# Cross-attention softmax: denominators summed over the partitions by GpSimd and inverted as 512 columns, in place of TensorE transposes

## The chip, the cores and the metric

The kernel runs on one core of one Trainium2 chip. The metric is the device time of one execution in microseconds (us). Engines are named as in the profile: PE (TensorE, matrix products) with PEld (its weight loads), DVE (VectorE), ACT (ScalarE), POOL (GpSimd) and SP (SyncE, which issues the transfers). A name with a q (POOLq, PEq) is the sequencer of that engine.

## What is computed

The reference is one layer of a perceiver on `x` (8 batches, 64 queries, 512 features): a cross-attention to `ctx_1024` (8 batches, 1601 keys, 512 features) with 16 heads of 64, then a self-attention, then a feed-forward block with quantised weights. The change is in the cross-attention alone:

```python
q = (xn @ w_q).reshape(B, SQ, NUM_HEADS, DIM_HEAD)
kv = context @ w_kv
...
scores = jnp.einsum('bqhd,bkhd->bhqk', q * SCALE, k)
attn = jax.nn.softmax(scores, axis=-1)
out = jnp.einsum('bhqk,bkhd->bqhd', attn, v).reshape(B, SQ, INNER)
```

A softmax divides each exponential by the sum of the exponentials over the keys. These sums are the denominators.

## The kernel before

The program has four stages: `prologue` (queries, absorbed with the key weights, so that the context itself serves as keys), `attention`, `self_attention` and `ffn`. `attention` takes most of the time. Its work is cut into 16 units (`UNITS`), one for each half batch: 512 columns (8 heads by 64 queries, `HALF`) against 1601 keys. A unit has 13 tiles (`KT`) of 128 keys, the last of 65, so there are 208 tiles. Keys lie on the partitions and the 512 (head, query) pairs on the free axis. The kernel writes fp32 operands as a high and a low part and forms each product from three matmuls (lines 98 to 100).

The order of the work is written out by hand as slots, one for each tile g, in `pe_slot`, `act_slot`, `dve_slot` and `sp_slot`. Each engine runs its own list of slots in order, and semaphores tie the lists together. In slot g PE forms the scores of tile g + 17 (`t_scores`, 12 matmuls), turns a tile of the context where one is due (`t_tr`, line 692) and then multiplies the exponentials of tile g with the context (`t_pv`, 12 matmuls into banks 4 to 7). ACT copies scores out of PSUM (line 532), exponentiates tile g + 2 (line 543) and rounds to the high part (line 550). DVE subtracts the running maximum (line 602), forms the low parts (lines 609, 615, 621, 576) and keeps the maximum (line 590).

POOL has one task in this stage: `g_sum` (line 682) adds the exponentials of the 13 tiles into `acc`, 12 additions of 128x512 in each unit, and waits for the exponential of its tile each time. Afterwards `acc` holds 128 partial sums for each of the 512 columns, one on each partition. Once in the program, between two of these additions, POOL also runs a PARTITION_ALL_REDUCE of two columns (line 1108).

At the end of a unit, in the last slot of its 13, the partial sums become reciprocals on all partitions in five steps:

1. `t_den_rows` (line 729): PE turns `acc` with four 128x128 transposes into bank 3 (`MISC`).
2. `v_den` (lines 626, 628, 630): DVE sums each row (now 4 per partition), takes 4 reciprocals per partition, and spreads each over 128 columns back into `acc`.
3. `t_den_cols` (line 735): PE turns this back with four transposes.
4. `a_rec` (line 569): ACT copies the result to `rec` in the next slot.
5. `v_out` (line 639): DVE, first in the next slot, multiplies banks 4 to 7 by `rec` into `ostage`, from where `store_sums` writes it to DRAM.

The first product of the next unit that writes bank 4 + c waits until `v_out` has read that bank (`s_o` in `t_pv`). Bank 3 is shared with the same kind of turning for the maxima (`t_max_rows`, `t_max_cols`, `a_max`). After the last unit DVE runs `cross_dve`: three `piece_low` (line 988), then the `v_out` of unit 15, then further pieces; POOL's additions are followed by `cross_pool`.

Of the kernel before, what the change touches and what calls it, by code (L numbers as in the profile page):

```python
# [23 lines left out]
F32 = mybir.dt.float32  # L24
F32R = mybir.dt.float32r
BF16 = mybir.dt.bfloat16
ALU = mybir.AluOpType
ACT = mybir.ActivationFunctionType
AX = mybir.AxisListType
# [103 lines left out]
def build(nc, A):  # L133
    with ExitStack() as ctx:
# [17 lines left out]
        for name, shape, dt in (  # L152
# [19 lines left out]
                ("ostage", [P, C, HALF], F32),  # L172
                ("w_out", [P, 2, D], BF16)):
            M[name] = mem.put(name, shape, dt)
# [268 lines left out]
def attention(nc, A, sem, mem, M, banks, dram):  # L443
    ident = M["ident"]
    scores, p_hi, p_lo, ct_hi, ct_lo, rawt = (M[n] for n in ("scores", "p_hi", "p_lo", "ct_hi", "ct_lo", "rawt"))
    aq_hi, aq_lo, aq_raw, nat_hi, nat_lo, nat_raw = (M[n] for n in ("aq_hi", "aq_lo", "aq_raw", "nat_hi", "nat_lo", "nat_raw"))
    mx, mb, acc, rec, col, ostage = (M[n] for n in ("mx", "mb", "acc", "rec", "col", "ostage"))
    absorbed_dram, sums_dram = dram["absorbed"], dram["sums"]
# [9 lines left out]
    s_sum = sem("sum_step")  # L458
    s_dt, s_dcol, s_drec, s_drep = sem("sum_transposed"), sem("sum_column"), sem("sum_inverted"), sem("sum_repeated")
    s_db, s_rec = sem("sum_broadcast"), sem("inverse_copied")  # L460
    s_nhi, s_nlo = sem("nat_hi_ready"), sem("nat_lo_ready")
# [102 lines left out]

    def a_rec(act, u):
        act.wait_ge(s_db, u + 1)
        if u:
            act.wait_ge(s_o, C * u)
        act.activation(rec[:, :], banks[MISC], ACT.Copy).then_inc(s_rec, 1)


    def v_ct(dve, m):
# [51 lines left out]
    def v_den(dve, u):  # L624
        dve.wait_ge(s_dt, u + 1)
        dve.tensor_reduce(col[:, 2, :], banks[MISC].rearrange("p (j n) -> p j n", j=4), AX.X, ALU.add).then_inc(s_dcol, 1)
        dve.wait_ge(s_dcol, u + 1)
        dve.reciprocal(col[:, 3, :], col[:, 2, :]).then_inc(s_drec, 1)
        dve.wait_ge(s_drec, u + 1)
        dve.tensor_copy(acc[:, u % 2, :].rearrange("p (j n) -> p j n", j=4),  # L630
                        col[:, 3, :].unsqueeze(2).to_broadcast([P, 4, P])).then_inc(s_drep, 1)

# [38 lines left out]
    def g_sum(pool, n):  # L671
        u, k = n // KT, n % KT
        r = kr(k)
        pool.wait_ge(s_exp, n + 1)
        if k == 1:
            if u >= 2:
                pool.wait_ge(s_db, u - 1)
            before = scores[:, (n - 1) % SCORES, :]
        else:
            pool.wait_ge(s_sum, (KT - 1) * u + k - 1)  # L680
            before = acc[0:r, u % 2, :]
        pool.tensor_tensor(acc[0:r, u % 2, :], scores[0:r, n % SCORES, :], before, ALU.add).then_inc(s_sum, 1)  # L682
# [26 lines left out]
    def t_max_rows(pe, u):  # L709
        pe.wait_ge(s_mx, (KT - 1) * (u + 1))  # L710
        if u >= 2:
            pe.wait_ge(s_rec, u - 1)
        for j in range(4):
            ins = pe.transpose(banks[MISC][:, j * P:(j + 1) * P], mx[:, j * P:(j + 1) * P], ident[:, :])
        ins.then_inc(s_mt, 1)

    def t_max_cols(pe, u):
# [3 lines left out]
        ins.then_inc(s_mb, 1)  # L721

    def t_den_rows(pe, u):
        pe.wait_ge(s_sum, (KT - 1) * (u + 1))
        pe.wait_ge(s_mb_out, min(u + 2, UNITS))
        if u == UNITS - 1:
            pe.wait_ge(s_rec, u)
        for j in range(4):
            ins = pe.transpose(banks[MISC][:, j * P:(j + 1) * P], acc[:, u % 2, j * P:(j + 1) * P], ident[:, :])
        ins.then_inc(s_dt, 1)  # L730

    def t_den_cols(pe, u):
        pe.wait_ge(s_drep, u + 1)
        for j in range(4):
            ins = pe.transpose(banks[MISC][:, j * P:(j + 1) * P], acc[:, u % 2, j * P:(j + 1) * P], ident[:, :])
        ins.then_inc(s_db, 1)

    def t_pv(pe, n):
        u, k = n // KT, n % KT
        r, s = kr(k), n % NATS  # L740
        pe.wait_ge(s_plo, n + 1)
        pe.wait_ge(s_nlo, n + 1)
        for c in range(C):
            if k == 0 and u:
                pe.wait_ge(s_o, C * (u - 1) + c + 1)
            w = slice(c * P, (c + 1) * P)
            ins = split3(pe.matmul, banks[4 + c], nat_hi[0:r, s, w], nat_lo[0:r, s, w],
                         p_hi[0:r, n % PTILES, :], p_lo[0:r, n % PTILES, :], k == 0, k == KT - 1)
        ins.then_inc(s_pv, 1)


# [14 lines left out]
    def pe_slot(pe, g):  # L766
# [5 lines left out]
        if n % KT == 0 and 0 < n <= TILES:  # L772
            t_max_rows(pe, n // KT - 1)
        if g >= 0 and g % KT == KT - 1:
            t_den_rows(pe, g // KT)
        if g >= 0:
            t_pv(pe, g)
        if n % KT == 0 and 0 < n <= TILES:
            t_max_cols(pe, n // KT - 1)
        if g >= 0 and g % KT == KT - 1:  # L780
            t_den_cols(pe, g // KT)

    def act_slot(act, g):
        n = g + AHEAD
        if n % KT == 1 and KT < n <= TILES + 1:
            a_max(act, n // KT - 1)
        if g > 0 and g % KT == 0:
            a_rec(act, g // KT - 1)
        if exists(g + 2):
# [177 lines left out]
    def cross_act(act):  # L967
        for n in range(EARLY):
            piece_high(act, n)
        act_slot(act, TILES)  # L970
        act.wait_ge(s_gate, 32)
# [96 lines left out]
    with nc.Block() as block:  # L1068
# [33 lines left out]
        def _(pool):  # L1102
            for n in range(TILES):
                if n % KT:
                    g_sum(pool, n)
                if n == WSCALE_TILE:
                    pool.wait_ge(s_wamax, 1)
# [567 lines left out]
```

## Time and profile before

| | |
|---|---|
| median of 3 runs | 1570.5 us (1565.8 to 1571.09) |
| the profiled execution, its own time | 1566.15 us |
| the profiled execution, span of the trace | 1564.2 us |
| PE busy | 1453.2 us, 93% of the span |
| PEld busy | 1159.9 us, 74% |
| DVE busy | 1084.7 us, 69% |
| ACT busy | 728.0 us, 47% |
| POOL busy | 348.0 us, 22% |
| mean granted clock of TensorE | 0.969 of full speed |

Busy time is the time in which an engine has an instruction of its own running. PE's ends are modelled, so its share says that it had work, not that it ran at its peak. The span has several stages, and a share over all of it is a mean over them. Idle time of an engine that does not set the end costs nothing. In the answers below an idle time in brackets stands behind an instruction with the event that ended it; "issue" means that the profile shows nothing that the engine waited for.

### The profile page before, as it was taken

The page shows a single profiled execution, that of the slowest core. Times are in us where ns is not written, and L with a number is a line of the kernel's source. Part 1 is how long each engine was busy: PE and PEld are TensorE (multiplying, and loading weights), DVE is VectorE, ACT ScalarE, POOL GpSimd, SP SyncE. Part 2 cuts the span into 40 slices and gives each one's busy share as a digit, 9 for nine tenths or more (in the row PEclk, how much of TensorE's full clock was granted, in tenths as well). Part 3 has the DMA queues.
Part 4 walks back from the last instruction along what each step waited for, and adds up shares of the span by engine and source line. Part 5 has one row for each costly group of instructions (what it writes and reads, how often), then busy time and mean ns, then how long its engine had stood idle before and what let it go on. Part 6 is the DMA issues. An engine that isn't in the chain of part 4 may idle for free. (4 is left out here: it accounts for less than half of the span.)

```text
span 1564.2 us, 19703 instructions
## 1 busy us (share of the span) xinstructions
PE 1453.2 (93%) x6882; PEld 1159.9 (74%) x6882; DVE 1084.7 (69%) x1541; ACT 728.0 (47%) x1256; POOL 348.0 (22%) x317
## 2 busy tenths in 40 slices
PE   4989999999999999999999999999999988887458
PEld 4877888888888888888888888888888866665333
DVE  6534767676767676777677766767676767794976
ACT  3433444444444444444444444444444344664645
POOL 3320212121212121222121212121212122241520
PEclk9999999999999999999999999999999998999658
DMA  4762333233324333342334233414341333785000
GB/s 167 214 205 91 108 125 105 78 125 108 112 72 131 118 98 100 119 130 93 111 122 138 85 114 112 152 65 130 117 141 48 114 138 99 276 270 126 0 1 27
DMA packets 144690, 183.30 MB, mean 117 GB/s; under 512 B 11448, under 2 KB 81592, under 8 KB 144592
## 3 DMA queue, kind: packets, MB, share of 16 engines
q1 hardware_dynamic: 141904, 179.42, 35.1%
q0 software_dynamic: 2688, 2.62, 1.0%
q8 instruction: 56, 0.92, 0.2%
q14 instruction: 42, 0.34, 0.1%
HBM read 147.92 MB, written 36.70 MB: 118 GB/s over the span
## 5 line engine op out<-in xcount | busy, mean ns | idle before, releaser
L609 DVE TENSOR_TENSOR p_lo<-scores,p_hi 128x512 fp32r<-128x512 f32 (+1 forms) x208 | 272.1, 1308 | 275.4 <-ACT p_hi L550 275.4
L682 POOL TENSOR_TENSOR acc<-scores,acc 128x512 f32<-128x512 f32 (+1 forms) x176 | 229.4, 1303 | 794.1 <-ACT scores L543 794.0
L98 PE MATMUL psum<-p_hi,nat_hi 128*128 128x512 f32 (+1 forms) x832 | 337.7, 406 | 11.6 <-DVE p_lo L609 10.0
L543 ACT ACTIVATE scores<-scores 128x512 f32<-128x512 f32 (+1 forms) x208 | 131.3, 631 | 454.4 <-DVE scores L602 454.3
L98 PE MATMUL psum<-aq_hi,ct_hi 128*128 128x512 f32 (+1 forms) x832 | 329.3, 396 | 0.0
L100 PE MATMUL psum<-p_hi,nat_lo 128*128 128x512 f32 (+1 forms) x832 | 327.3, 393 | 0.0
L99 PE MATMUL psum<-p_lo,nat_hi 128*128 128x512 f32 (+1 forms) x832 | 326.3, 392 | 0.0
L100 PE MATMUL psum<-aq_hi,ct_lo 128*128 128x512 f32 (+1 forms) x832 | 325.8, 392 | 0.0
L99 PE MATMUL psum<-aq_lo,ct_hi 128*128 128x512 f32 (+1 forms) x832 | 325.2, 391 | 0.0
L98 PEld LDWEIGHTS psum<-p_hi,nat_hi 128*128 128x128 f32 (+1 forms) x832 | 157.8, 190 | 45.9 <-DVE p_lo L609 14.6
L100 PEld LDWEIGHTS psum<-p_hi,nat_lo 128*128 128x128 f32 (+1 forms) x832 | 157.3, 189 | 34.5
L532 ACT ACTIVATE scores<-psum 128x512 f32<-128x512 f32 (+1 forms) x208 | 122.2, 588 | 126.0 <-PE psum L100 124.9
L100 PEld LDWEIGHTS psum<-aq_hi,ct_lo 128*128 128x128 f32 (+1 forms) x832 | 153.4, 184 | 37.1
L99 PEld LDWEIGHTS psum<-p_lo,nat_hi 128*128 128x128 f32 (+1 forms) x832 | 158.0, 190 | 29.5
L99 PEld LDWEIGHTS psum<-aq_lo,ct_hi 128*128 128x128 f32 (+1 forms) x832 | 153.6, 185 | 35.4
L98 PEld LDWEIGHTS psum<-aq_hi,ct_hi 128*128 128x128 f32 (+1 forms) x832 | 153.6, 185 | 34.2
L590 DVE TENSOR_TENSOR mx<-scores,mx 128x512 f32<-128x512 f32 (+1 forms) x176 | 120.3, 683 | 44.1 <-ACT scores L532 44.1
L615 DVE TENSOR_TENSOR nat_lo<-nat_raw,nat_hi 128x512 fp32r<-128x512 f32 (+1 forms) x208 | 142.2, 684 | 1.2 <-ACT nat_hi L557 1.2
L602 DVE TENSOR_TENSOR scores<-scores,mb 128x512 f32<-128x512 f32 (+1 forms) x208 | 141.7, 681 | 0.0
L557 ACT ACTIVATE nat_hi<-nat_raw 128x512 fp32r<-128x512 f32 (+1 forms) x208 | 128.2, 616 | 0.0
L550 ACT ACTIVATE p_hi<-scores 128x512 fp32r<-128x512 f32 (+1 forms) x208 | 128.1, 616 | 0.0
L576 DVE TENSOR_TENSOR ct_lo<-psum,ct_hi 128x512 fp32r<-128x512 f32 (+1 forms) x104 | 68.7, 661 | 9.7 <-ACT ct_hi L521 9.7
(201 smaller groups left out, 1482.8 us busy)
## 6 DMA issues: line engine op xcount, KB each, us to landing
nat_raw<-in_ctx SPq DMA_DIRECT2D x192, 256.0 KB
rawt<-in_ctx SPq DMA_DIRECT2D x96, 256.0 KB
aq_raw<-in_L_ffn_w SPq DMA_DIRECT2D x64, 256.0 KB, 3.3
ctx_sums<-ostage SPq DMA_DIRECT2D x16, 1024.0 KB, 6.4
sums_raw<-ctx_sums SPq DMA_DIRECT2D x32, 512.0 KB, 7.2
absorbed_q<-stage SPq DMA_DIRECT2D x32, 448.0 KB, 4.3
aq_raw<-absorbed_q SPq DMA_DIRECT2D x56, 256.0 KB, 3.1
w_quantised<-w_out SPq DMA_DIRECT2D x32, 128.0 KB, 3.0
```

Of the source, the lines that this page charges most:

```text
L98: mm(out, wh, xh, start=first, stop=False)
L99: mm(out, wh, xl, start=False, stop=False)
L100: return mm(out, wl, xh, start=False, stop=last)
L532: act.activation(scores[0:r, n % SCORES, :], banks[n % 2][0:r, :], ACT.Copy).then_inc(s_out, 1)
L543: act.activation(scores[0:r, n % SCORES, :], scores[0:r, n % SCORES, :], ACT.Exp).then_inc(s_exp, 1)
L550: act.activation(p_hi[0:r, n % PTILES, :], scores[0:r, n % SCORES, :], ACT.Copy).then_inc(s_phi, 1)
L557: act.activation(nat_hi[0:r, n % NATS, :], nat_raw[0:r, n % NATS, :], ACT.Copy).then_inc(s_nhi, 1)
L590: dve.tensor_tensor(mx[0:r, :], scores[0:r, n % SCORES, :], before, ALU.max).then_inc(s_mx, 1)
L602: dve.tensor_tensor(scores[0:r, n % SCORES, :], scores[0:r, n % SCORES, :], mb[0:r, :], ALU.subtract).then_inc(s_sub, 1)
L609: dve.tensor_tensor(p_lo[0:r, n % PTILES, :], scores[0:r, n % SCORES, :], p_hi[0:r, n % PTILES, :], ALU.subtract).then_inc(s_plo, 1)
L615: dve.tensor_tensor(nat_lo[0:r, n % NATS, :], nat_raw[0:r, n % NATS, :], nat_hi[0:r, n % NATS, :], ALU.subtract).then_inc(s_nlo, 1)
L682: pool.tensor_tensor(acc[0:r, u % 2, :], scores[0:r, n % SCORES, :], before, ALU.add).then_inc(s_sum, 1)
```

## The change

The two groups of transposes, the sum over rows, the spreading and ACT's copy go. In their place POOL runs one PARTITION_ALL_REDUCE of 128x512 behind the last addition of each unit (`g_den`), which leaves the sum over all 128 partitions on every partition in a new buffer `den`; DVE then takes the reciprocal of all 512 columns in one instruction straight into `rec`. `v_out` stays as it is. Bank 3 no longer serves the denominators, so PE's waits for that go too.

```diff
     def v_den(dve, u):
-        dve.wait_ge(s_dt, u + 1)
-        dve.tensor_reduce(col[:, 2, :], banks[MISC].rearrange("p (j n) -> p j n", j=4), AX.X, ALU.add).then_inc(s_dcol, 1)
-        dve.wait_ge(s_dcol, u + 1)
-        dve.reciprocal(col[:, 3, :], col[:, 2, :]).then_inc(s_drec, 1)
-        dve.wait_ge(s_drec, u + 1)
-        dve.tensor_copy(acc[:, u % 2, :].rearrange("p (j n) -> p j n", j=4),
-                        col[:, 3, :].unsqueeze(2).to_broadcast([P, 4, P])).then_inc(s_drep, 1)
+        dve.wait_ge(s_den, u + 1)
+        if u:
+            dve.wait_ge(s_o, C * u)
+        dve.reciprocal(rec[:, :], den[:, :]).then_inc(s_rec, 1)
...
     def t_max_rows(pe, u):
         pe.wait_ge(s_mx, (KT - 1) * (u + 1))
-        if u >= 2:
-            pe.wait_ge(s_rec, u - 1)
...
-    def t_den_rows(pe, u):
...
-    def t_den_cols(pe, u):
...
+    def g_den(pool, u):
+        pool.wait_ge(s_sum, (KT - 1) * (u + 1))
+        if u:
+            pool.wait_ge(s_rec, u)
+        pool.partition_all_reduce(den[:, :], acc[:, u % 2, :], P, bass.bass_isa.ReduceOp.add).then_inc(s_den, 1)
...
     def act_slot(act, g):
...
-        if g > 0 and g % KT == 0:
-            a_rec(act, g // KT - 1)
...
             for n in range(TILES):
                 if n % KT:
                     g_sum(pool, n)
+                if n % KT == KT - 1:
+                    g_den(pool, n // KT)
```

POOL's list is the first place where instructions move. These are the additions of the first unit and the start of the second, before and then with the change. ISA ahead of a named row is the sequencer's MODIFY_POOL_CONFIG.

```order
L682 TENSOR_TENSOR acc<-scores 128x512
L682 TENSOR_TENSOR acc<-scores,acc 128x512 x10
L682 TENSOR_TENSOR acc<-scores,acc 65x512
L682 TENSOR_TENSOR acc<-scores 128x512
L682 TENSOR_TENSOR acc<-scores,acc 128x512 x10
```

```order
L671 TENSOR_TENSOR acc<-scores 128x512
L671 TENSOR_TENSOR acc<-scores,acc 128x512 x10
L671 TENSOR_TENSOR acc<-scores,acc 65x512
L728 ISA
L728 ISA den<-acc 128x512
L671 ISA
L671 TENSOR_TENSOR acc<-scores 128x512
```

Between the last addition of a unit and the first of the next there are now a configuration of POOL, the all-reduce and a second configuration; all 16 units have them.

DVE's list is the second place: the end of the last slot of the first unit and the start of the next slot, before and then with the change.

```order
L621 TENSOR_TENSOR aq_lo<-aq_raw,aq_hi 128x512
L590 TENSOR_TENSOR mx<-scores,mx 128x512
L576 TENSOR_TENSOR ct_lo<-psum,ct_hi 128x512
L626 TENSOR_REDUCE col<-psum 128x4
L628 RECIPROCAL col<-col 128x4
L630 COPY acc<-col 128x512
L639 TENSOR_TENSOR ostage<-psum,rec 128x512 x4
L602 TENSOR_TENSOR scores<-scores,mb 128x512
```

```order
L613 TENSOR_TENSOR aq_lo<-aq_raw,aq_hi 128x512
L582 TENSOR_TENSOR mx<-scores,mx 128x512
L568 TENSOR_TENSOR ct_lo<-psum,ct_hi 128x512
L620 RECIPROCAL rec<-den 128x512
L628 TENSOR_TENSOR ostage<-psum,rec 128x512 x4
L594 TENSOR_TENSOR scores<-scores,mb 128x512
```

One reciprocal of 512 columns stands where three instructions stood, and `v_out` and the whole next slot are behind it.

The end of the stage is the third place: DVE's list around the last unit, before and then with the change.

```order
L609 TENSOR_TENSOR p_lo<-scores,p_hi 65x512
L626 TENSOR_REDUCE col<-psum 128x4
L628 RECIPROCAL col<-col 128x4
L630 COPY acc<-col 128x512
L988 TENSOR_TENSOR sums_lo_1253<-sums_raw_1238,sums_hi_1250 128x1024
```

```order
L601 TENSOR_TENSOR p_lo<-scores,p_hi 65x512
L620 RECIPROCAL rec<-den 128x512
L960 TENSOR_TENSOR sums_lo_1254<-sums_raw_1239,sums_hi_1251 128x1024
L960 TENSOR_TENSOR sums_lo_1255<-sums_raw_1240,sums_hi_1252 128x1024
L960 TENSOR_TENSOR sums_lo_1256<-sums_raw_1241,sums_hi_1253 128x1024
L628 TENSOR_TENSOR ostage<-psum,rec 128x512 x4
```

The pieces of the next stage (`piece_low`) stand behind the reciprocal of the last unit, as they stood behind the spreading before.

## Rows read from the trace of the kernel before

**Rows 1.** Windows: stretch, PE, PEld, DVE, ACT, POOL busy, granted clock, DMA.
```profile
500.00:800.00 300.00, 299.15 (x1399) 244.43 (x1398) 213.63 (x305) 136.79 (x254) 62.87 (x48) 1.00 0.33 109
```

**Rows 2.** Timeline, PE: end of unit 0 and the next slot (start, duration).
```profile
229.04 0.60 PE L692 MATMUL psum<-ident,rawt 128*128 128x128 f32 x4
229.47 0.60 PE L729 MATMUL psum<-ident,acc 128*128 128x128 f32 x4
229.83 0.48 PE L98 MATMUL psum<-p_hi,nat_hi 65*128 65x512 f32 x1
...
235.85 0.60 PE L692 MATMUL psum<-ident,rawt 128*128 128x128 f32 x4
236.21 0.48 PE L98 MATMUL psum<-p_hi,nat_hi 128*128 128x512 f32 x1
```

**Rows 3.** Timeline, POOL: last addition of units 0, 1, 14, 15; unit 1's first.
```profile
215.83 1.30 POOL L682 TENSOR_TENSOR acc<-scores,acc 65x512 f32<-65x512 f32 x1 [6.61 <-ACT scores L543]
226.59 1.29 POOL L682 TENSOR_TENSOR acc<-scores 128x512 f32<-128x512 f32 x1 [9.46 <-ACT scores L543]
...
293.57 1.29 POOL L682 TENSOR_TENSOR acc<-scores,acc 65x512 f32<-65x512 f32 x1 [6.30 <-ACT scores L543]
...
1275.94 1.29 POOL L682 TENSOR_TENSOR acc<-scores,acc 65x512 f32<-65x512 f32 x1 [4.15 <-ACT scores L543]
...
1334.55 1.29 POOL L682 TENSOR_TENSOR acc<-scores,acc 65x512 f32<-65x512 f32 x1 [2.50 <-ACT scores L543]
```

**Rows 4.** Timeline, POOL, DVE and ACT around the one all-reduce of the program.
```profile
657.47 1.30 POOL L682 TENSOR_TENSOR acc<-scores,acc 128x512 f32<-128x512 f32 x1 [4.57 <-ACT scores L543]
...
662.76 0.63 ACT L543 ACTIVATE scores<-scores 128x512 f32<-128x512 f32 x1 [1.47 <-DVE scores L602]
...
664.25 0.62 POOL L1108 PARTITION_ALL_REDUCE gmax<-amax  x1 [5.48 <-issue]
...
664.55 0.68 DVE L615 TENSOR_TENSOR nat_lo<-nat_raw,nat_hi 128x512 fp32r<-128x512 f32 x1
...
672.22 4.40 POOL L682 TENSOR_TENSOR acc<-scores,acc 128x512 f32<-128x512 f32 x2 [7.34 <-ACT scores L543]
```

**Rows 5.** Timeline, DVE: `v_den` and `v_out` at the ends of units 0, 1, 14.
```profile
227.06 1.37 DVE L609 TENSOR_TENSOR p_lo<-scores,p_hi 128x512 fp32r<-128x512 f32 x1 [1.22 <-ACT p_hi L550]
...
231.08 0.68 DVE L626 TENSOR_REDUCE col<-psum 128x4 f32<-128x512 f32 x1
...
233.99 2.48 DVE L639 TENSOR_TENSOR ostage<-psum,rec 128x512 f32<-128x512 f32 x4 [1.56 <-ACT rec L569]
...
307.26 0.68 DVE L626 TENSOR_REDUCE col<-psum 128x4 f32<-128x512 f32 x1
...
1285.20 0.68 DVE L626 TENSOR_REDUCE col<-psum 128x4 f32<-128x512 f32 x1
```

**Rows 6.** Groups by form, DVE: reciprocals of 4 and of 16 columns (busy, mean ns).
```profile
L628 DVE RECIPROCAL col<-col 128x4 f32<-128x4 f32 x16 | 2.9, 178 | 0.6
L1287 DVE RECIPROCAL att_small<-att_small 128x16 f32<-128x16 f32 x4 | 1.0, 253 | 0.1
```

**Rows 7.** Groups by form, POOL: a fill of one column.
```profile
L1666 POOL MEMSET const-float32-1.0<- 128x1 f32 x1 | 0.1, 98 | 0.0
```

**Rows 8.** Timeline, PE: two waits at the end of unit 14, and 9 matmuls after.
```profile
1286.61 1.09 PE L735 MATMUL psum<-ident,acc 128*128 128x128 f32 x4 [2.54 <-DVE acc L630]
1289.26 0.77 PE L98 MATMUL psum<-p_hi,nat_hi 128*128 128x512 f32 x1 [1.56 <-DVE ostage L639]
1289.83 0.63 PE L99 MATMUL psum<-p_lo,nat_hi 128*128 128x512 f32 x1
...
1293.24 0.52 PE L98 MATMUL psum<-p_hi,nat_hi 128*128 128x512 f32 x1
```

**Rows 9.** Timeline, DVE: end of unit 15 and the next stage's first pieces.
```profile
1339.94 0.69 DVE L626 TENSOR_REDUCE col<-psum 128x4 f32<-128x512 f32 x1 [2.35 <-PE psum L729]
...
1341.22 3.49 DVE L988 TENSOR_TENSOR sums_lo<-sums_raw,sums_hi 128x1024 fp32r<-128x1024 f32 x3
```

More of the change, by code:

```diff
@@ L172, in build @@
                 ("ostage", [P, C, HALF], F32),
-                ("w_out", [P, 2, D], BF16)):
+                ("w_out", [P, 2, D], BF16), ("den", [P, HALF], F32)):
             M[name] = mem.put(name, shape, dt)
@@ L446, in attention @@
     aq_hi, aq_lo, aq_raw, nat_hi, nat_lo, nat_raw = (M[n] for n in ("aq_hi", "aq_lo", "aq_raw", "nat_hi", "nat_lo", "nat_raw"))
-    mx, mb, acc, rec, col, ostage = (M[n] for n in ("mx", "mb", "acc", "rec", "col", "ostage"))
+    mx, mb, acc, rec, col, ostage, den = (M[n] for n in ("mx", "mb", "acc", "rec", "col", "ostage", "den"))
     absorbed_dram, sums_dram = dram["absorbed"], dram["sums"]
@@ L458, in attention @@
     s_sum = sem("sum_step")
-    s_dt, s_dcol, s_drec, s_drep = sem("sum_transposed"), sem("sum_column"), sem("sum_inverted"), sem("sum_repeated")
-    s_db, s_rec = sem("sum_broadcast"), sem("inverse_copied")
+    s_den, s_rec = sem("sum_over_keys_ready"), sem("sum_inverted")
     s_nhi, s_nlo = sem("nat_hi_ready"), sem("nat_lo_ready")
@@ L563, in a_aq @@
         act.activation(aq_hi[:, (v + 1) % 2, i, :], aq_raw[:, q % 2, :], ACT.Copy).then_inc(s_aq_hi, 1)
[L565 to L569, printed above, removed]
     def v_ct(dve, m):
@@ L676, in g_sum @@
             if u >= 2:
-                pool.wait_ge(s_db, u - 1)
+                pool.wait_ge(s_den, u - 1)
             before = scores[:, (n - 1) % SCORES, :]
@@ L721, in t_max_cols @@
         ins.then_inc(s_mb, 1)
-    def t_den_rows(pe, u):
[L724 to L730, printed above, removed]
-    def t_den_cols(pe, u):
[L733 to L736, printed above, removed]
     def t_pv(pe, n):
@@ L773, in pe_slot @@
             t_max_rows(pe, n // KT - 1)
-        if g >= 0 and g % KT == KT - 1:
-            t_den_rows(pe, g // KT)
         if g >= 0:
@@ L779, in pe_slot @@
             t_max_cols(pe, n // KT - 1)
-        if g >= 0 and g % KT == KT - 1:
-            t_den_cols(pe, g // KT)
     def act_slot(act, g):
@@ L969, in cross_act @@
             piece_high(act, n)
-        act_slot(act, TILES)
         act.wait_ge(s_gate, 32)
```

## The prediction

> **What bounds the kernel now.** I read the windows by stage first, then the timelines of PE, DVE and POOL at the end of a unit, then the groups by form for prices. In the attention stage PE is busy for 299.15 of 300 us at full granted clock [rows 1]. PE sets the time there, so only what shortens PE's list, or makes PE wait, counts. DVE has some 86 of those 300 us free and POOL 237, so work put on them is paid for only where it is late.
>
> **What the change removes.** Eight transposes per unit leave PE. From the context's turning to the product's first matmul it is 0.79 us with the group of line 729 between them, and 0.36 us one slot later without it [rows 2], so a group costs 0.43 us. The group of line 735 has the same shape and is priced alike: 0.87 us per unit. In units 0 to 13 PE is full, which gives 14 x 0.87 = **12.2 us**. In units 14 and 15 the product behind waits for something else anyway, and I count nothing. ACT's copy and DVE's row sum and spreading are off PE's path; their going gains nothing beyond this.
>
> **What it adds.** Around the one all-reduce there is now, POOL's list shows two gaps [rows 4]. The addition ends at 658.77 and the all-reduce starts at 664.25: 5.48 us of "issue", with the first configuration in it. The all-reduce ends at 664.87 and the next addition starts at 672.22, though the exponential that it is said to wait for had ended at 663.39: 7.35 us, with the second. I take 5.48 us ahead of each of the 16 all-reduces and 7.35 us behind.
>
> The reciprocal of 512 columns: 4 columns take 178 ns and 16 take 253 ns [rows 6], 6.25 ns a column, so 253 + 496 x 6.25 = 3.35 us. Its bounds are 0.7 us (an ordinary DVE pass, as L626 [rows 5]) and 8.1 us (512 / 16 x 253 ns).
>
> The all-reduce of 512 columns, called T, has no row. Below, it costs at least what an addition of 512 columns costs, 1.3 us [rows 3]. Above: two columns took 0.62 us; less the 98 ns of a one-column fill [rows 7] that is 0.26 us a column if the columns go one after the other, 134 us in all. No row is nearer to one end than to the other, since 0.62 us is either one passage over the partitions for both columns or two passages. I take the middle in ratio, **T = 13 us**, and keep both ends.
>
> **What of it is on the path.** In unit 0 the last addition ends at 217.13 [rows 3], so the all-reduce ends at 222.61 + T. DVE comes to `v_den` at 231.08 [rows 5]; until then it does not wait. From there the reciprocal and the first of four `v_out` take 3.35 + 0.7 us, to 235.2. The next unit's first product was at 236.21 [rows 2] and would now be ready 0.87 us earlier, at 235.3. So up to T = 231.08 - 222.61 = 8.5 us everything is hidden, and the longer reciprocal just fits; above that each us of T is a us of PE in that unit. DVE's next slot (maximum, low parts) is queued behind the waiting reciprocal, but its products are wanted a slot later, so it adds nothing. In unit 1, which has no context to turn, the last addition ends at 294.86 and `v_den` starts at 307.26: 6.9 us are hidden. The even units 0 to 12 repeat the first case and the odd ones up to 13 the second, 7 of each. (In unit 6 the all-reduce of two columns comes just ahead [rows 4] and leaves less; I count it like the others.) In unit 14 PE has only half of its work left per slot: the addition ends at 1277.23, `v_den` is at 1285.20 [rows 5], and 2.5 us are hidden. In unit 15 nothing is: the addition ends at 1335.84, the reciprocal ends at 1335.84 + 5.48 + T + 3.35 = 1344.7 + T, and the three pieces that the next stage starts from, at 1341.22 before [rows 9], stand behind it, as do `v_out` and the store that the next stage loads again. That unit loses 3.5 + T.
>
> POOL's next additions start 7.35 us behind the all-reduce. The copy of scores that reuses a buffer (line 531's wait) wants the first of them two slots, some 12 us, after it was due at 226.59 [rows 3]. At T = 13 that addition is done at 244.3, 5 us past this, but ACT's list is then late by as much, since DVE is. I count nothing for it.
>
> **Clock.** In unit 14 PE waits 2.54 and 1.56 us, and the 9 matmuls from 1289.83 to 1293.24 start 0.43 us apart [rows 8]. That is the lower of the two levels, 1.2 instead of 2.4 GHz; at the higher they would be 0.21 us apart, so it costs some 2 us. A wait of 4 to 8 us per unit should do the same each time: 15 x 2 = 30 us.
>
> **The sum** at T = 13: even units 7 x 4.5 = 32; odd 7 x 6.1 = 43; unit 14 10.5; unit 15 16.5; clock 30; removed -12.2; together +120 us. On the profiled execution's 1566.15 us that is **1686 us**. The median of the runs shown is 4 us higher and moves nothing here.
>
> **Rivals.**
>
> *The all-reduce is short and hidden* (not slower). It streams its columns, T is 1.3 to 7 us. For: 512 columns on POOL elsewhere take 1.3 us [rows 3], and 0.62 us for two may be a fixed passage. Then -12.2 and unit 15's 3.5 + T remain: at 1.3 us -7.3 (1559), at 4 us -3 with 1.7 in unit 14 (1563), at 7 us +4 (1570). It turns at T = 5.5. Even here the gain hardly reaches 0.5% (8 us), about what a measurement of this kernel can tell from no change, because the last unit gives back what the others save. Chance 0.22; of it 0.04 for more than 8 us, if the configurations or T are shorter than any row.
>
> *The all-reduce holds DVE.* A DVE pass with both inputs in SBUF beside an addition of POOL takes 1.37 us [rows 5], where the same shape takes 0.68 in L615 beside the all-reduce of two columns [rows 4]. If 512 columns block DVE as an addition does, DVE still has some 7 us of its slot to do when the all-reduce ends, and reaches `v_den` that much later: with T = 5 the even units lose 5 + 7 - 8.5 = 3.5 us and the odd ones 5.1, units 14 and 15 11 us, about 1650 with the clock; with T = 13, 1785. Chance 0.14. The Trainium skill, "SBUF — State Buffer", section "SBUF: two separate sides", calls the pair of ports that the two engines share an exclusive lock, held for the whole instruction, against a DVE operation with two SBUF inputs; the longer L609 agrees, L615 does not show it.
>
> *It costs 0.12 us a column.* Between the ends, T = 62 us, if the columns overlap only in part. All terms grow with T: 14 units lose 760, unit 14 60, unit 15 66, clock 30, less 12.2: 2470 us. Chance 0.14. The Trainium skill, "GPSIMD Engine Reference", section "Cross-partition — where GPSIMD wins", gives 247.7 us for a reduction over the partitions of 2048 columns with another instruction; by estimate that is 62 us for 512, and by it the time would be this rival's. No run here shows that instruction.
>
> *Columns one after the other*, T = 134 us. The two-column row allows it exactly. 14 units lose 1768, units 14 and 15 269, with clock and removal about 3620 us. Chance 0.17.
>
> **How the numbers follow.** The forecast, T between 8 and 35 us without DVE held, has 0.33; its own range is 1580 to 2040. The range given leaves out the last rival (0.17) and little else: 1556 to 2490. Faster by over 0.5%: 0.04. Within 0.5%: most of the rest of the first rival, 0.18. Slower: 0.78.
>
> **What would show it.** Right: 16 all-reduces of about 13 us; DVE idle ahead of the reciprocal, which takes 3.35 us; PE waiting for `ostage` at each unit's first product, 4 to 8 us, with a clock below 1.00 in the windows; the last unit some 16 us later. Wrong: all-reduces below 7 us with PE still full through the units; DVE passes of several us beside the all-reduce; or a reciprocal far from 3.35 us. If later configurations are shorter than the single pair of rows, every threshold above rises by the difference.

## The result, and the profile after

The changed kernel takes 1592.85 us (median of 4 executions, 1590.27 to 1594.11), the kernel before 1569.62 us beside it (4 executions, 1565.8 to 1571.09). The ratio is 1.015, with a 95% interval of 1.0127 to 1.0173: slower, by 23 us. The forecast was slower by 116 us.

The page of the profiled execution (1590.27 us), first its busy times, then two of its groups (busy, mean ns of one, idle time ahead of them):

```profile
span 1588.2 us, 19464 instructions
PE 1447.2 (91%) x6754; PEld 1150.0 (72%) x6754; DVE 1128.9 (71%) x1509; ACT 717.3 (45%) x1240; POOL 405.1 (26%) x333
...
L98 PE MATMUL psum<-p_hi,nat_hi 128*128 128x512 f32 (+1 forms) x832 | 337.5, 406 | 30.3 <-DVE ostage L628 18.6
...
L728 POOL PARTITION_ALL_REDUCE den<-acc x16 | 56.4, 3528 | 98.2 <-issue 98.2
```

PE is busy for 6 us less, as fewer transposes should make it, and yet the span grew by 24 us. The all-reduces take 3.5 us in the mean, a quarter of what was assumed.

The windows, over a stretch inside the stage of attention (columns as in [rows 1]):

```profile
500.00:800.00 300.00, 293.20 (x1353) 238.56 (x1352) 222.53 (x293) 133.44 (x247) 76.39 (x52) 1.00 0.34 108
```

PE now stands still for 6.8 us of 300, where it stood still for 0.85 [rows 1], and the granted clock stays at 1.00. So PE waits, and in this stretch the clock has no part in it.

What PE waits for, in the list of its waits of the changed kernel (us in total, times, longest):

```profile
PE psum L98 <- DVE ostage L628: 18.6, 14, 10.4
PE psum L681 <- DVE ct_lo L568: 13.9, 8, 2.4
PE psum L98 <- DVE p_lo L601: 11.6, 10, 1.9
PE psum L98 <- issue: 8.9, 2, 7.4
```

and the lines of the same view of the kernel before:

```profile
PE psum L98 <- DVE p_lo L609: 10.0, 10, 1.9
PE psum L692 <- DVE ct_lo L576: 3.7, 8, 1.5
PE psum L98 <- DVE ostage L639: 1.6, 1, 1.6
PE psum L98 <- issue: 1.5, 1, 1.5
```

Two waits for DVE grew: `ostage` is `v_out`, which frees the banks for the next unit's products, and `ct_lo` is the low part of a turned context tile; until DVE has read it, PE can't turn the next tile into the same bank. The 7.4 us of "issue" are one wait, ahead of the first matmul of the next stage, and belong to unit 15. The timeline of the changed kernel at the end of unit 0 shows how they come about (start, duration, idle time ahead in brackets):

```profile
215.70 1.30 POOL L671 TENSOR_TENSOR acc<-scores,acc 65x512 f32<-65x512 f32 x1 [6.61 <-ACT scores L542]
222.89 3.90 POOL L728 PARTITION_ALL_REDUCE den<-acc  x1 [5.88 <-issue]
222.99 0.68 DVE L613 TENSOR_TENSOR aq_lo<-aq_raw,aq_hi 128x512 fp32r<-128x512 f32 x1
223.82 2.50 DVE L582 TENSOR_TENSOR mx<-scores,mx 128x512 f32<-128x512 f32 x1
...
231.76 3.34 DVE L620 RECIPROCAL rec<-den 128x512 f32<-128x512 f32 x1
233.50 1.28 POOL L671 TENSOR_TENSOR acc<-scores 128x512 f32<-128x512 f32 x1 [6.71 <-issue]
234.84 0.60 PE L681 MATMUL psum<-ident,rawt 128*128 128x128 f32 x4
235.21 2.48 DVE L628 TENSOR_TENSOR ostage<-psum,rec 128x512 f32<-128x512 f32 x4
236.05 0.47 PE L98 MATMUL psum<-p_hi,nat_hi 128*128 128x512 f32 x1 [0.60 <-DVE ostage L628]
...
239.51 1.36 DVE L601 TENSOR_TENSOR p_lo<-scores,p_hi 128x512 fp32r<-128x512 f32 x1 [1.22 <-ACT p_hi L549]
...
242.60 0.68 DVE L568 TENSOR_TENSOR ct_lo<-psum,ct_hi 128x512 fp32r<-128x512 f32 x1
243.43 0.63 PE L681 MATMUL psum<-ident,rawt 128*128 128x128 f32 x4 [1.66 <-DVE ct_lo L568]
```

and the last two of them in the kernel before:

```profile
241.40 0.68 DVE L576 TENSOR_TENSOR ct_lo<-psum,ct_hi 128x512 fp32r<-128x512 f32 x1
242.22 0.63 PE L692 MATMUL psum<-ident,rawt 128*128 128x128 f32 x4 [0.30 <-DVE ct_lo L576]
```

The all-reduce ends at 226.79, long before DVE comes to the reciprocal at 231.76. DVE does not wait for the sum at all; it comes late by itself. Beside the all-reduce one DVE pass, the maximum, takes 2.50 us instead of 0.68. DVE then reaches the end of the unit at 231.76, where it was at 231.08 before [rows 5]; it is not later than that because POOL, busy with the all-reduce and the configuration behind it, adds nothing beside the next `p_lo`, which takes 0.69 us (at 228.75) and not 1.37 [rows 5]. `v_out` starts 3.45 us after the reciprocal, at 235.21 instead of 233.99, and PE waits 0.60 us for it. Later in the same slot of DVE `ct_lo` is late by 1.20 us, and PE's next turning waits 1.66 us for it; before, it started at 242.22, after 0.30 us of waiting.

To see where the 24 us of span lie, the span is cut at four starts on PE: the first product of unit 0, of unit 14 and of unit 15, and the first matmul of the next stage. Before, these are 160.22, 1224.02, 1289.26 and 1342.87; after, 160.10, 1233.40, 1303.88 and 1365.28.

| profiled execution against before, us | units 0 to 13 | unit 14 | unit 15 | the rest | span |
|---|---|---|---|---|---|
| kernel before, length | 1063.8 | 65.2 | 53.6 | 381.6 | 1564.2 |
| changed kernel | +9.5 | +5.2 | +7.8 | +1.5 | +24.0 |
| e1_copy | -13.6 | +3.0 | +4.8 | +3.7 | -2.1 |
| e2_reduce_only | +8.4 | -0.6 | +1.3 | +4.6 | +13.7 |
| e3_earlier | -3.9 | +6.0 | +7.7 | +4.5 | +14.3 |
| e4_ct_first | +13.1 | +5.2 | +8.1 | +1.2 | +27.6 |
| e5_old_ends | +12.0 | -0.3 | +0.6 | -0.6 | +11.7 |
| e6_late_load | +10.2 | +1.7 | +11.0 | +4.8 | +27.7 |
| e7_all | -0.5 | -0.3 | 0.0 | -1.3 | -2.1 |
| e9_short_reduce | +1.3 | +2.5 | +5.0 | +3.0 | +11.8 |
| e10_best | -10.6 | -0.3 | -1.9 | -0.8 | -13.6 |
| e11_before_order | -3.6 | -0.4 | -2.4 | +0.3 | -6.1 |

The rest, which the change doesn't touch, is 1.2 to 4.8 us longer in the runs whose last unit ends with an all-reduce and lies between -1.3 and +0.3 in those whose last unit ends by transposes alone; no run shows why. The columns are read from one profiled execution of each kernel; the verdicts below go by the medians.

### The profile page after: what moved, and what is told of

Its sections match the earlier page's. It is cut to its first block and busy times, and to the rows that moved or that the text cites. A ratio compares the mean times of both kernels' runs of the same rounds, so it can differ in the third digit from the quotient of the medians.

```text
span 1588.2 us, 19464 instructions
## 1 busy us (share of the span) xinstructions
PE 1447.2 (91%) x6754; PEld 1150.0 (72%) x6754; DVE 1128.9 (71%) x1509; ACT 717.3 (45%) x1240; POOL 405.1 (26%) x333
## 5 line engine op out<-in xcount | busy, mean ns | idle before, releaser
L601 DVE TENSOR_TENSOR p_lo<-scores,p_hi 128x512 fp32r<-128x512 f32 (+1 forms) x208 | 260.7, 1253 | 275.8 <-ACT p_hi L549 275.8
L98 PE MATMUL psum<-p_hi,nat_hi 128*128 128x512 f32 (+1 forms) x832 | 337.5, 406 | 30.3 <-DVE ostage L628 18.6
L582 DVE TENSOR_TENSOR mx<-scores,mx 128x512 f32<-128x512 f32 (+1 forms) x176 | 142.7, 811 | 34.3 <-ACT scores L531 33.7
L607 DVE TENSOR_TENSOR nat_lo<-nat_raw,nat_hi 128x512 fp32r<-128x512 f32 (+1 forms) x208 | 145.6, 700 | 1.2 <-ACT nat_hi L556 1.2
L728 POOL PARTITION_ALL_REDUCE den<-acc x16 | 56.4, 3528 | 98.2 <-issue 98.2
```

The costliest lines, as they stand in the source:

```text
L98: mm(out, wh, xh, start=first, stop=False)
L582: dve.tensor_tensor(mx[0:r, :], scores[0:r, n % SCORES, :], before, ALU.max).then_inc(s_mx, 1)
L601: dve.tensor_tensor(p_lo[0:r, n % PTILES, :], scores[0:r, n % SCORES, :], p_hi[0:r, n % PTILES, :], ALU.subtract).then_inc(s_plo, 1)
L607: dve.tensor_tensor(nat_lo[0:r, n % NATS, :], nat_raw[0:r, n % NATS, :], nat_hi[0:r, n % NATS, :], ALU.subtract).then_inc(s_nlo, 1)
```

## The experiments

Two theories for units 0 to 13. **D**: DVE is late because the reciprocal takes 3.34 us of its list where three short passes stood. **H**: DVE is late because the all-reduce holds one of its passes. For the end, **E**: units 14 and 15 lose because nothing covers the all-reduce there. Each ratio is against the kernel before on the same chip, which took 1568.34 us beside e1, e2, e3 and e5, 1566.58 beside e4, e6, e7 and e9, and 1567.62 beside e8, e10 and e11.

**e1_copy: a copy in place of the reciprocal.**

```diff
-        dve.reciprocal(rec[:, :], den[:, :]).then_inc(s_rec, 1)
+        dve.tensor_copy(rec[:, :], den[:, :]).then_inc(s_rec, 1)
```

> The changed kernel with a plain copy of the 512 sums where the reciprocal stood, so the output is multiplied by the sum instead of divided. Theory D (the reciprocal's 3.34 us in DVE's list make the first v_out and, in every second unit, the next context tile's low part late, and PE waits for both): a copy of some 0.45 us starts v_out 2.9 us earlier, PE no longer waits at the unit ends, units 0 to 13 take 12 us less than before instead of 9.5 more, and units 14 and 15 give 3 us each: about 1565 us, a ratio of 0.997 to the kernel before. Rival H (the all-reduce holds a DVE pass for 1.8 us in every unit, and that is what makes DVE late): the 9.5 us of units 0 to 13 stay, only the ends gain 6 us: about 1587 us, 1.011.

Measured: 1564.17 us, ratio 0.9975 (0.9964 to 0.9986). The timeline of e1_copy at the end of unit 0:

```profile
222.36 2.50 DVE L582 TENSOR_TENSOR mx<-scores,mx 128x512 f32<-128x512 f32 x1 [0.15 <-ACT scores L531]
...
230.29 0.42 DVE L620 COPY rec<-den 128x512 f32<-128x512 f32 x1
230.84 2.48 DVE L628 TENSOR_TENSOR ostage<-psum,rec 128x512 f32<-128x512 f32 x4
```

The held pass is still there, and PE's wait for `ostage` remains once in the program, at unit 14 (8.2 us). Units 0 to 13 save 13.6 us, about the 12.2 that the prediction gave for the transposes. So the saving is real, the hold by itself costs nothing in this order, and D holds.

**e2_reduce_only: the kernel before, with an all-reduce of unread zeros behind each unit.**

```diff
+    def g_den(pool, u):
+        pool.wait_ge(s_sum, (KT - 1) * (u + 1))
+        pool.wait_ge(s_den, u + 1)
+        pool.partition_all_reduce(den[:, 0:w], den[:, 0:w], P, bass.bass_isa.ReduceOp.add).then_inc(s_den, 1)
```

> The kernel before with the all-reduce of 512 columns added behind each unit's last addition, on a buffer of zeros that nothing reads; transposes, spreading and ACT's copy stay. It shows the price of POOL's side alone (all-reduce, two configurations, holding). H: DVE held 1.8 us in every unit makes v_out or the low part late: PE loses 0.5 to 1.5 us in units 0 to 13, 1580 to 1590 us in all, 1.006 to 1.013. D: the hold alone fits into DVE's idle time (1.2 us ahead of each p_lo, and the wait for ACT's copy ahead of v_out): within 4 us of the kernel before, 0.998 to 1.003.

Measured: 1579.23 us, ratio 1.0061 (1.0042 to 1.008): H's lower end, and not what D named. A line of PE's waits in e2_reduce_only:

```profile
PE psum L736 <- DVE acc L631: 5.9, 9, 1.9
```

With the transposes still in place, PE waits for DVE's spreading at the end of its slot, and there 1.8 us of hold are felt: units 0 to 13 lose 8.4 us, most of it at this place. The hold costs something only where PE asks for DVE's work soon after it.

**e9_short_reduce: the long reciprocal without the hold.** Only 64 of the 512 columns are summed; the other 448 denominators are one.

```diff
-        pool.partition_all_reduce(den[:, :], acc[:, u % 2, :], P, bass.bass_isa.ReduceOp.add).then_inc(s_den, 1)
+        pool.partition_all_reduce(den[:, 0:64], acc[:, u % 2, 0:64], P, bass.bass_isa.ReduceOp.add).then_inc(s_den, 1)
...
+            pool.memset(den[:, :], 1.0).then_inc(s_den, 1)
```

> The changed kernel with the all-reduce cut to 64 of the 512 columns (the other 448 are set to one and not summed); the reciprocal of 512 columns stays. Taking away the copy for the reciprocal left units 0 to 13 without a wait though the all-reduce still held DVE. This takes away the hold and keeps the reciprocal. If either one alone is hidden and only both together are late (theory B): units 0 to 13 take 10 to 13 us less than before, units 14 and 15 some 2.5 us less than in the changed kernel: 1566 us, 0.999. If the reciprocal alone is enough (theory D): DVE is 0.8 us earlier than in the changed kernel in each unit, which takes 10 us off, and units 0 to 13 come out within 3 us of before: 1577 us, 1.005.

Measured: 1578.36 us, ratio 1.0077 (1.0062 to 1.0093), near the value named for D. Two lines of e9_short_reduce's timeline at the end of unit 0 and one of PE's slot after it:

```profile
222.85 0.69 DVE L582 TENSOR_TENSOR mx<-scores,mx 128x512 f32<-128x512 f32 x1 [0.15 <-ACT scores L531]
...
229.97 3.34 DVE L620 RECIPROCAL rec<-den 128x512 f32<-128x512 f32 x1
...
241.65 0.63 PE L681 MATMUL psum<-ident,rawt 128*128 128x128 f32 x4 [1.69 <-DVE ct_lo L568]
```

No pass is held, and the waits for `ostage` are gone but for unit 14. The waits for `ct_lo` stay (13.6 us, 8 times). Units 0 to 13 come to +1.3 us. With e1_copy this gives the four corners, one of them not measured: neither cost -12.2 (by the prediction's sum), the hold alone -13.6, the reciprocal alone +1.3, both +9.5. The reciprocal is worth some 13 to 15 us, and the hold some 8 us on top of it, though nothing without it.

**e3_earlier: the reciprocal ahead of `p_lo`, where DVE is idle.**

```diff
         if exists(g + 2):
             v_sub(dve, g + 2)
+        if g >= 0 and g % KT == KT - 1:
+            v_den(dve, g // KT)
         if exists(g + 1):
             v_plo(dve, g + 1)
...
-        if g >= 0 and g % KT == KT - 1:
-            v_den(dve, g // KT)
```

> The changed kernel with the reciprocal moved up in DVE's list, within the same slot, from the end to the place between the subtraction of the maximum and p_lo, where DVE idles 1.22 us waiting for ACT. D: v_out and the next slot come 1.2 us earlier; PE's wait for v_out (0.6 us in each of units 0 to 13) goes, that for the low part (1.7 us in every second unit) falls to about 0.4: 14 x 0.6 + 7 x 1.3 = 17 us, about 1575 us, 1.004. If DVE's order is not the cause: within 4 us of the changed kernel, 1592 us, 1.015. Units 14 and 15 stay as they are in both.

Measured: 1580.71 us, ratio 1.007 (1.005 to 1.009), between the two values named. The timeline of e3_earlier in that slot, and PE two slots on:

```profile
229.21 3.34 DVE L620 RECIPROCAL rec<-den 128x512 f32<-128x512 f32 x1
232.47 0.62 DVE L601 TENSOR_TENSOR p_lo<-scores,p_hi 128x512 fp32r<-128x512 f32 x1
...
243.63 0.63 PE L681 MATMUL psum<-ident,rawt 128*128 128x128 f32 x4 [0.94 <-DVE ct_lo L568]
```

`p_lo` elsewhere waits 1.22 us for ACT; behind the early reciprocal it waits for nothing. The gap takes up part of the reciprocal. Units 0 to 13 go from +9.5 to -3.9 us, the waits for `ostage` there are gone, and the waits for `ct_lo` are shorter, 0.94 us, but not as short as the 0.4 that was expected (9.6 us, 9 times).

**e4_ct_first: `ct_lo` straight behind `p_lo` in the first slot of a unit.**

```diff
             v_plo(dve, g + 1)
+        if g > 0 and g % KT == 0 and turned(n + 2):
+            v_ct(dve, ctx_tile(n + 2))
```

> The changed kernel with one DVE pass moved in the first slot of each unit: the low part of the turned context tile (for which PE waits 1.7 us in every second unit) goes from the end of the slot to right behind p_lo. If that wait is a matter of DVE's order: 7 x 1.3 = 9 us of units 0 to 13 go, about 1583 us, 1.009; the waits for v_out stay. If PE then only waits elsewhere by as much: 1592 us, 1.015.

Measured: 1594.44 us, ratio 1.0179 (1.0159 to 1.0199): a miss, and no gain. Timelines of DVE and PE in e4_ct_first:

```profile
241.65 0.69 DVE L568 TENSOR_TENSOR ct_lo<-psum,ct_hi 128x512 fp32r<-128x512 f32 x1 [0.64 <-ACT ct_hi L520]
...
242.49 0.63 PE L681 MATMUL psum<-ident,rawt 128*128 128x128 f32 x4 [0.61 <-DVE ct_lo L568]
...
249.88 0.63 PE L681 MATMUL psum<-ident,rawt 128*128 128x128 f32 x4 [1.28 <-DVE ct_lo L568]
```

The pass moved up waits 0.64 us for ACT, and PE's wait of 1.66 us became 0.61 here and 1.28 a slot later (16.0 us for `ct_lo` in the program, against 13.9). So it is not this one pass's place that is wrong: DVE's whole list is late, and a reordering that adds idle time to it makes it later.

**e5_old_ends: units 14 and 15 by transposes, as before; the other 14 as changed.**

```diff
     def v_den(dve, u):
+        if u >= OLD:
...
+                if n % KT == KT - 1 and n // KT < OLD:
                     g_den(pool, n // KT)
```

> The changed kernel with the way of before (transposes, row sum, spreading, ACT's copy) for units 14 and 15 alone. Theory E (these two have too little work left to hide configuration, all-reduce and reciprocal, and cost 5.2 and 9.4 us): both costs go, 1592.85 - 14.6 = 1578 us, 1.006. Rival: the next stage waits for its loads anyway and the loss at the end turns up there again: less than 6 us gained, 1587 or more, 1.011.

Measured: 1578.68 us, ratio 1.0061 (1.0041 to 1.0081). Units 14 and 15 are back at -0.3 and +0.6 us. E is shown: these two cost some 13 us in the changed kernel.

**e6_late_load: the next stage's early loads, and the split of its weights, four slots later.** The edit moves more than the 2 MB of weights that the expectation names: the same function also loads 1 MB of `x` and 0.25 MB of bias. The timeline of the changed kernel around the last two units:

```profile
1285.45 1.29 POOL L671 TENSOR_TENSOR acc<-scores,acc 65x512 f32<-65x512 f32 x1 [4.15 <-ACT scores L542]
1296.31 3.25 POOL L728 PARTITION_ALL_REDUCE den<-acc  x1 [9.57 <-issue]
1299.59 3.35 DVE L620 RECIPROCAL rec<-den 128x512 f32<-128x512 f32 x1 [5.48 <-POOL den L728]
1303.88 0.76 PE L98 MATMUL psum<-p_hi,nat_hi 128*128 128x512 f32 x1 [10.38 <-DVE ostage L628]
...
1357.46 3.25 POOL L728 PARTITION_ALL_REDUCE den<-acc  x1 [6.50 <-issue]
1360.74 3.35 DVE L620 RECIPROCAL rec<-den 128x512 f32<-128x512 f32 x1 [8.03 <-POOL den L728]
```

Here DVE does wait for the sum. The gap ahead of the all-reduce of unit 14 is 9.57 us, where it is 5.7 to 6.2 in units 0 to 13; the loads run in that gap.

```diff
-    WV_SLOT = [FREE + 5 + 2 * c for c in range(C)]
+    WV_SLOT = [FREE + 9 + 2 * c for c in range(C)]
...
-                if g == FREE:
+                if g == FREE + 4:
                     cross_sp_early(sp)
```

> The changed kernel with the 2 MB load of the next stage's value weights (and its splitting) issued 4 slots later, past the end of unit 14. In unit 14 POOL stood 9.6 us ahead of the all-reduce instead of 5.8 in the others. If the load beside it delays POOL's code (theory: the configuration fetches code by DMA), the gap falls to about 5.8 and PE's wait of 10.4 us in unit 14 to some 6.6: about 1589 us, 1.013. If the gap is the configuration's own, it stays at 9.6 and the time at 1592, 1.015, or more if the later splitting is late.

Measured: 1591.17 us, ratio 1.0156 (1.0136 to 1.0177), between the two values named. The same place in the timeline of e6_late_load:

```profile
1293.64 3.25 POOL L728 PARTITION_ALL_REDUCE den<-acc  x1 [6.03 <-issue]
...
1301.22 0.76 PE L98 MATMUL psum<-p_hi,nat_hi 128*128 128x512 f32 x1 [6.88 <-DVE ostage L628]
```

With the loads away, the gap is 6.03 us and PE's wait falls from 10.38 to 6.88. So the loads stretched it, 3.3 MB in all; which of them, and how, no run shows. Unit 15, in which the loads now run and the split of the weights comes later, loses 11.0 us instead of 7.8, so the time stays within the interval of the changed kernel.

**e7_all: e3, e4 and e5 together.**

> Three edits together on the changed kernel: reciprocal moved up ahead of p_lo, low part of the context tile moved up in the first slot, and the way of before for units 14 and 15. From the runs so far: units 0 to 13 took 4 us less than before with the reciprocal moved up; the low part gives another 5 to 7 us; the ends cost 1.5 us. 1569 - 4 - 6 + 1.5 = 1560 us, 0.994. If the saving of 12 us on PE can't be had beside POOL's all-reduce, 1566 or more, 0.998.

Measured: 1565.82 us, ratio 0.9997 (0.9987 to 1.0008), a miss by 6 us. The ends are as before, and waits for `ct_lo` of 13.1 us in 9 times remain. Units 0 to 13 come to -0.5 us, where e3's part alone had -3.9: e4's part harms here as it does alone.

**e10_best and e11_before_order: `v_sub` ahead of `v_out`.** e10_best has e3 and e5 and, in the first slot of a unit, `v_out` behind the subtraction; e11_before_order is the kernel before with this exchange alone.

```diff
-        if g > 0 and g % KT == 0:
-            v_out(dve, g // KT - 1)
         if exists(g + 2):
             v_sub(dve, g + 2)
+        if g > 0 and g % KT == 0:
+            v_out(dve, g // KT - 1)
```

> The changed kernel with the reciprocal moved up ahead of p_lo, the way of before for units 14 and 15, and in the first slot of each unit the subtraction of the maximum ahead of v_out instead of behind it, so that ACT's exponential runs beside v_out and DVE does not idle 1.22 us ahead of the next p_lo. Theory B (the all-reduce and the reciprocal are free where DVE's idle time takes them up): no wait for v_out or a low part is left in units 0 to 13, 10 to 12 us less than before, ends as before: 1556 to 1559 us, 0.993 to 0.995. Rival (DVE is full there, a pass moved up makes another late, as the low part moved up did): 1564 to 1568 us, 0.998 to 1.001.

> The kernel before with only that swap (subtraction of the maximum ahead of v_out in the first slot of each unit): tells whether a gain of the run beside it is the swap's own. PE has no wait there to lose: 0.998 to 1.002 if the swap alone gives nothing. If it is the swap that gains, it shows here too, 0.995 or less.

Measured: e10_best 1556.74 us, ratio 0.9927 (0.9916 to 0.9939), faster than both kernels. e11_before_order 1560.70 us, ratio 0.9956 (0.9939 to 0.9973). "PE has no wait there to lose" was wrong: the seven waits for `ct_lo` in units 0 to 13 are gone in it, and PE's list is 3.5 us shorter at just these places. In e10_best five waits for `ct_lo` and `v_out`, 4.3 us in all, are left in units 0 to 13. The timeline of e10_best at the end of unit 0:

```profile
233.62 0.68 DVE L601 TENSOR_TENSOR scores<-scores,mb 128x512 f32<-128x512 f32 x1
234.22 2.47 DVE L645 TENSOR_TENSOR ostage<-psum,rec 128x512 f32<-128x512 f32 x4
236.62 0.90 DVE L608 TENSOR_TENSOR p_lo<-scores,p_hi 128x512 fp32r<-128x512 f32 x1
...
240.74 0.60 PE L698 MATMUL psum<-ident,rawt 128*128 128x128 f32 x4
```

In the old order DVE does `v_out`, subtracts, and then stands idle for 1.22 us until ACT has made `p_hi` from the result. With the subtraction first, ACT works while DVE does `v_out`, and `p_lo` waits for nothing; here it also meets only the end of POOL's addition and takes 0.90 us, not 1.36. The matmul at 240.74 has no wait. By the medians more than half of the gain is owed to this exchange, which has nothing to do with the denominators. What the all-reduce adds, with its place in DVE's list mended and the last two units left as they were, is 0.9927 / 0.9956 = 0.997, some 4 us, with intervals that just touch; in units 0 to 13 it is 10.6 - 3.6 = 7 us of the 12.2 that the transposes take.

**e8_widths: the price of the all-reduce by columns.** The kernel before, with an all-reduce of unread zeros behind each unit, of 16, 32, 64, 128, 192, 256, 384 and 512 columns in units 0 to 7, and again in 8 to 15.

```diff
+        w = (16, 32, 64, 128, 192, 256, 384, 512)[u % 8]
```

> The kernel before with an all-reduce behind each unit on a buffer of zeros that nothing reads, 16, 32, 64, 128, 192, 256, 384 and 512 columns wide in units 0 to 7 and again in 8 to 15. If the columns stream (theory): 0.5 us plus 5.7 ns a column from 64 (0.86 us) and 512 (3.4 us), so 0.6, 0.7, 0.9, 1.2, 1.6, 2.0, 2.7, 3.4 us. If there is a step at some width, or the two-column 0.62 us were two passages, the short ones lie off that line. The DVE pass held beside it should be longer than its usual 0.68 us by about the all-reduce's length less what runs before the pass starts.

Its time was taken once, 1575.07 us, and carries nothing here. Its timeline of POOL, for 32, 64 and 512 columns in the first round, and for 32, 128, 256 and 384 in the second:

```profile
301.06 0.55 POOL L757 PARTITION_ALL_REDUCE den<-den  x1 [6.12 <-issue]
374.88 1.42 POOL L757 PARTITION_ALL_REDUCE den<-den  x1 [5.84 <-issue]
...
759.28 3.25 POOL L757 PARTITION_ALL_REDUCE den<-den  x1 [6.02 <-issue]
...
912.47 0.60 POOL L757 PARTITION_ALL_REDUCE den<-den  x1 [5.88 <-issue]
...
1065.31 1.09 POOL L757 PARTITION_ALL_REDUCE den<-den  x1 [5.99 <-issue]
...
1217.03 1.81 POOL L757 PARTITION_ALL_REDUCE den<-den  x1 [5.84 <-issue]
1291.26 2.53 POOL L757 PARTITION_ALL_REDUCE den<-den  x1 [9.51 <-PE psum L736]
```

From 0.55 us for 32 columns to 3.25 for 512 is 5.6 ns a column, and 128, 256 and 384 columns lie on that line: 0.37 us plus 5.6 ns a column. The 64 columns took 0.73 us at the least in e9_short_reduce, which lies on it too. The expected line was 0.5 us plus 5.7 ns. It is the line of the shortest rows: in the even units, where 16, 64 and 192 columns fall, the all-reduce met DVE's passes (last section) and took 0.6 to 1.0 us more, 1.42 us for the 64 above, 1.06 and 1.44 for 16, 2.03 and 2.17 for 192. The maximum on DVE beside it took its usual 0.69 us up to 64 columns, 1.07 beside 192, 1.14 to 1.24 beside 256 and 2.48 beside 512.

## Why the prediction was wrong

The sign was right, by luck, and the size was not. Two steps failed.

**The size of T.** "No row is nearer to one end than to the other" led to T = 13 us. The 16 all-reduces took 3.25 to 4.02 us, 3.42 in the median. Its price is a small fixed cost and 5.6 ns a column, so the 0.62 us for two columns [rows 4] was nearly all fixed; the first rival's reading was the right one. At 3.4 us the prediction's own sum is -12.2 for units 0 to 13, +0.9 for unit 14 and +6.9 for unit 15: -4.4 us, about 1562, and no longer slower. The term that made the forecast slower was not there. What made the kernel slower is mostly the second step, put at nothing in the prediction: units 0 to 13 came to +9.5 us where the sum has -12.2. The other part is the longer gap ahead of the all-reduce of unit 14 (below).

**"Its products are wanted a slot later, so it adds nothing."** This was said of DVE's next slot, queued behind the reciprocal. It is true that PE wants `ct_lo` a slot later, but DVE's slot with `v_out` in it ends no sooner: before the change PE already waited there in seven of the 14 units, 0.25 to 0.53 us, 2.2 in all (the eighth wait of the view, 1.5 us, lies ahead of unit 0). A wait that is already there says that the spare time of that chain is zero: what comes on top is paid in full. `v_out` starts 1.22 us later than before, `ct_lo` 1.20, and the wait grew by 1.36 us (0.30 to 1.66). The prediction read the slack of `v_out` alone. That DVE is busy for 71% of the span didn't help: in a usual slot of this stage it is idle for the 1.22 us in which ACT works for it, and that gap takes no work from behind it in the list. Counting it, DVE's slots behind the late one follow each other every 5.59 us (the subtraction starts at 243.20, 248.79 and 254.38) and PE's every 5.91 (the turning at 249.38 and 255.29), so a delay is made up by only 0.3 us a slot.

The saving itself runs into the same wait. Counted from PE's first score matmul in the last slot of unit 0, PE comes to that turning after 15.45 us with the transposes (e11_before_order) and after 14.58 without them (e10_best), where it waits for nothing in both: 0.87 us earlier, as the prediction has it. DVE starts `ct_lo` after 15.08 us in the kernel before and after 14.84 in e3_earlier, only 0.24 earlier. So PE waits 0.94 us there in e3_earlier and not 0.30, and by these numbers a list of DVE as long as before would have given back the even units' share of the saving, 7 x 0.87 = 6 us.

What this comes to in units 0 to 13: the waits for `ct_lo` grew by 10.2 us, those for `ostage` there are 18.6 - 10.4 = 8.2 us, and the transposes saved 12.2. That makes +6.2 of the +9.5 measured. Most of the remaining 3 us is in how the list counts: the records of matmuls overlap, and a wait counts from the modelled end of the one before. In unit 0 the first product starts 1.21 us after the context's turning (234.84 to 236.05), where it was 0.36 [rows 2]: 0.85 us more, for a listed wait of 0.60. Some 0.2 us in each of the 13 waits for `ostage` is some 3 us. The 1.6 us more for `p_lo` lie in unit 15.

Point by point:

- *The saving of 12.2 us*: held. 13.6 us in e1_copy.
- *The reciprocal of 3.35 us*: held, 3.34 or 3.35 us in all 16.
- *"The longer reciprocal just fits"*: true of `v_out` without the hold (e9_short_reduce has no wait for `ostage` at these places); with it DVE was 0.68 us late at `v_den`, and PE waited 0.60.
- *The configurations, 5.48 us ahead and 7.35 behind*: held in units 0 to 13 (5.7 to 6.2, and 6.7 to 7.8); later pairs cost about as much as the first. In unit 14 the first of them took 9.57, and that is why unit 14 lost 5.2 us where the sum with the measured T gives 0.9.
- *Unit 15, 3.5 + T*: held, 6.9 by the measured T and 7.8 in the trace.
- *The clock, 30 us*: did not come. No wait in units 0 to 13 was as long as the 4 to 8 us that the term was built on, and the window above shows 1.00. Behind unit 14, after a wait of 10.38 us, the first product's row is 0.76 us long where those of units 0 to 13 are 0.47, as it was before [rows 8]; the mean granted clock of units 14 and 15 is 0.95 and 0.86, where it was 0.98 and 0.90.
- *The rival that the all-reduce holds DVE*: its mechanism is real, its size was not, as it was priced with 7 us of DVE's slot held and one pass of 0.68 us was held for 1.8 us more. The Trainium skill, "SBUF — State Buffer", section "SBUF: two separate sides", gives the rule, an exclusive lock; by that rule the trace agrees, 2.50 us against 0.68.
- *0.12 us a column, and one column after the other*: both out; 5.6 ns a column. The figure in the Trainium skill, "GPSIMD Engine Reference", section "Cross-partition — where GPSIMD wins", is for another instruction, which no run here shows, and it does not carry over to this one.

Open: what makes the rest of the program 1 to 5 us longer behind a last unit with an all-reduce, and why 4.3 us of waits stay in e10_best.

## What to carry to other kernels

Where a change makes one instruction of a helping engine longer, look in the list of waits for every wait of the bounding engine on that helper: one that is already there, however short, has no spare time left, and the whole delay will be paid in it; a busy share of 70% does not contradict this. A saving on the bounding engine brings it to such a wait earlier, and is lost there unless the helper's list gets shorter too. Price an operation that the trace shows at one tiny size as a fixed cost plus columns, and don't take the middle of bounds a hundred times apart as a forecast. Before adding work to an in-order list, look for the place where the engine waits for another one, and put the work there: the same 3.34 us cost about 13 us less over 14 units ahead of `p_lo` than at the end of the slot.

## What the runs showed of the hardware

- PARTITION_ALL_REDUCE over 128 partitions of fp32 takes 0.37 us plus 5.6 ns a column on POOL, read from 32 to 512 columns where it is not held (e8_widths).
- It holds DVE passes with two inputs in SBUF, and is held by them. In the changed kernel the all-reduce of unit 0 started 0.10 us ahead of a DVE pass by the records; the pass took its usual 0.68 us and the all-reduce 3.90 instead of 3.25. The next such pass took 2.50. In e9_short_reduce, where 64 columns mostly take under a microsecond, no pass took over 0.72 us beside it. `v_out`, which has one input in PSUM, took its usual 0.68 to 0.69 us beside 384 columns (e8_widths, at 1291.84).
- Every change between additions and all-reduce on POOL costs, not the first alone: some 6 us ahead and 7 us behind, in units 0 to 13 alike, and 9.6 us ahead beside 3.3 MB of loads. The Trainium skill, "GPSIMD Engine Reference", section "Instruction dispatch", gives about 6 us for the first call of a freshly loaded kernel; the trace agrees for the way there, and shows as much again for the way back.
